# Last causal attention of a one-core kernel: the border of the maximum pass is added inside VectorE's maximum, and the weighing by value is issued in two halves

### What is the reference?

```python
qkv = jnp.einsum('bsd,ndh->bnsh', x, W_qkv)
q, k, v = jnp.split(qkv, 3, axis=-1)
scale = 1.0 / jnp.sqrt(head_dim)
attn = jnp.einsum('bnqh,bnkh->bnqk', q, k) * scale
mask = -10000000000.0 * (1.0 - jnp.tril(jnp.ones((S, S))))
attn = jax.nn.softmax(attn + mask, axis=-1)
out = jnp.einsum('bnqk,bnkh->bnqh', attn, v)
...
return jnp.einsum('bds,nhd->bsd', out, W_out)
```

### What was edited?

The second product of the maximum pass goes. Where a unit ends on the diagonal, VectorE's plain reduction is replaced by one instruction that adds a row of borders from SBUF to the scores, writes the sum back over them in PSUM, and takes the maximum; the other units keep the plain reduction, which no longer negates. The border tile is built once, on VectorE. The sign is turned when the maxima are written as bf16. The weighing of a block of keys is split: its first half (queries 0 to 511, which only the first four blocks of keys have) stays behind the second tile of the next block, its second half goes behind the third.

```diff
--- before.py
+++ after.py
@@ -41,6 +41,7 @@
 CLASSES = 4
 NEAR = (2, 2, 3, 8)
 RING = 3
+LOWEST = -3.0e38
 
 
 class Chain:
@@ -1275,12 +1276,14 @@
     shift = k.sb("shift", [P, 2, J, QUAD, ROWS], BF16)
     rows = k.sb("rows", [QUAD * ROWS, T], BF16)
     accS = k.sb("accS", [P, T])
+    barrier = k.sb("barrier", [P, BANK])
     loaded = S("loaded")
     parts_loaded = [S("parts_loaded") for _ in range(SETS)]
     rows_loaded = [S("rows_loaded") for _ in range(2)]
     nat_in_psum, nat_read, chain, shift_ready = S("nat_in_psum"), S("nat_read"), S("chain"), S("shift_ready")
     tile_in_psum, tile_read = S("tile_in_psum"), S("tile_read")
     weighed, acc_cleared, acc_copied = S("weighed"), S("acc_cleared"), S("acc_copied")
+    barrier_ready = S("barrier_ready")
     loads = [(identb[:], k.dram["identb"]), (later[:], k.dram["later"]), (gather[:], k.dram["gather"]),
              (kh[KSPLIT:FULL, :, :], k.dram["ones"])]
     acc = ps[:, 4 * BANK:6 * BANK]
@@ -1351,12 +1354,8 @@
                 if m >= 2:
                     pe.wait_ge(nat_read, m - 1)
                 to = ps[:, (6 + m % 2) * BANK:(6 + m % 2) * BANK + (c1 - c0) * P]
-                last = mm(to, qh[0:KSPLIT, held(g, h), r * P:(r + 1) * P], kh[0:KSPLIT, held(g, h), c0 * P:c1 * P],
-                          start=True, stop=True)
-                if c1 == r + 1:
-                    last = mm(to[:, (c1 - c0 - 1) * P:(c1 - c0) * P], identb[:], later[:], start=False, stop=True,
-                              skip_group_check=True)
-                last.then_inc(nat_in_psum, 1)
+                mm(to, qh[0:KSPLIT, held(g, h), r * P:(r + 1) * P], kh[0:KSPLIT, held(g, h), c0 * P:c1 * P],
+                   start=True, stop=True).then_inc(nat_in_psum, 1)
 
             def turn_rows(g):
 
@@ -1384,24 +1383,24 @@
                         last = mm(slot(t)[:, 0:P], later[:], identb[:], start=False, stop=True, skip_group_check=True)
                 last.then_inc(tile_in_psum, 1)
 
-            def weigh(g, c):
-
+            def weigh(g, c, half):
+
+                q0, q1 = max(half * BANK, c * P), (half + 1) * BANK
+                if q0 >= q1:
+                    return
                 pe.wait_ge(tile_read, tile_no(g, c, QUAD - 1) + 1)
                 if c == 0:
                     if g == 0:
                         pe.wait_ge(acc_cleared, 1)
                     else:
                         pe.wait_ge(acc_copied, g)
-                for half in range(2):
-                    q0, q1 = max(half * BANK, c * P), (half + 1) * BANK
-                    if q0 >= q1:
-                        continue
-                    for h in range(QUAD):
-                        at = ((g * QUAD + h) * J + c) * (HD + 1)
-                        last = mm(acc[32 * h:32 * h + HD + 1, q0:q1], v1[:, at:at + HD + 1],
-                                  pT[:, c % 2, h, q0 - c * P:q1 - c * P], start=(c == 0), stop=True,
-                                  skip_group_check=(c > 0), tile_position=(0, 32 * h))
-                last.then_inc(weighed, 1)
+                for h in range(QUAD):
+                    at = ((g * QUAD + h) * J + c) * (HD + 1)
+                    last = mm(acc[32 * h:32 * h + HD + 1, q0:q1], v1[:, at:at + HD + 1],
+                              pT[:, c % 2, h, q0 - c * P:q1 - c * P], start=(c == 0), stop=True,
+                              skip_group_check=(c > 0), tile_position=(0, 32 * h))
+                if half == 1:
+                    last.then_inc(weighed, 1)
 
             def turn_sums(g):
 
@@ -1425,15 +1424,15 @@
                         if c == 1 and h == 2 and g > 0:
                             turn_sums(g - 1)
                         scores(g, c, h)
-                        if h == 1 and (g > 0 or c > 0):
-                            weigh(*((g, c - 1) if c else (g - 1, J - 1)))
+                        if h in (1, 2) and (g > 0 or c > 0):
+                            weigh(*((g, c - 1) if c else (g - 1, J - 1)), h - 1)
                         if g + 2 < GROUPS:
                             for _ in range(BESIDE[c]):
                                 natural(g + 2, n)
                                 n += 1
                     if c == 0 and g + 1 < GROUPS:
                         turn_rows(g + 1)
-            weigh(GROUPS - 1, J - 1)
+            weigh(GROUPS - 1, J - 1, 1)
             turn_sums(GROUPS - 1)
 
         @block.vector
@@ -1441,6 +1440,11 @@
             link = Chain(dve, chain)
             v = nc.vector
             v.memset(acc, 0.0).then_inc(acc_cleared, 1)
+            v.memset(barrier[:], 0.0).then_inc(barrier_ready, 1)
+            dve.wait_ge(loaded, 16 * len(loads))
+            dve.wait_ge(barrier_ready, 1)
+            v.tensor_copy(barrier[:, BANK - P:BANK], later[:]).then_inc(barrier_ready, 1)
+            dve.wait_ge(barrier_ready, 2)
 
             def maximum(g, n):
 
@@ -1449,19 +1453,24 @@
                 m = g * QUAD * UNITS + n
                 to = second[:, h, r - J // 2:r - J // 2 + 1] if c0 else best[:, g % 2, h, r:r + 1]
                 dve.wait_ge(nat_in_psum, m + 1)
-                v.tensor_reduce(to, ps[:, (6 + m % 2) * BANK:(6 + m % 2) * BANK + (c1 - c0) * P], AX.X, ALU.max,
-                                negate=True).then_inc(nat_read, 1)
+                score = ps[:, (6 + m % 2) * BANK:(6 + m % 2) * BANK + (c1 - c0) * P]
+                if c1 == r + 1:
+                    v.tensor_tensor_reduce(score, score, barrier[:, BANK - (c1 - c0) * P:BANK], 1.0, LOWEST, ALU.add, ALU.max,
+                                           to).then_inc(nat_read, 1)
+                else:
+                    v.tensor_reduce(to, score, AX.X, ALU.max).then_inc(nat_read, 1)
 
             for g in range(GROUPS):
                 for n in range(QUAD * UNITS):
                     maximum(g, n)
                 dve.wait_ge(nat_read, (g + 1) * QUAD * UNITS)
-                link(v.tensor_tensor(best[:, g % 2, :, J // 2:J], best[:, g % 2, :, J // 2:J], second[:], ALU.min))
+                link(v.tensor_tensor(best[:, g % 2, :, J // 2:J], best[:, g % 2, :, J // 2:J], second[:], ALU.max))
                 mine = best[:, g % 2].rearrange("p h r -> p r h")
                 if g >= 2:
                     dve.wait_ge(tile_read, rows_no(g - 2) + 1)
-                link(v.tensor_copy(shift[:, g % 2, :, :, 0], mine))
-                v.tensor_tensor(shift[:, g % 2, :, :, 1], mine, shift[:, g % 2, :, :, 0], ALU.subtract).then_inc(shift_ready, 1)
+                link(v.tensor_scalar(shift[:, g % 2, :, :, 0], mine, -1.0, None, ALU.mult))
+                v.scalar_tensor_tensor(shift[:, g % 2, :, :, 1], mine, -1.0, shift[:, g % 2, :, :, 0], ALU.mult,
+                                       ALU.subtract).then_inc(shift_ready, 1)
 
         @block.scalar
         def _(act):
```

### Where does the old version spend its time?

One profiled execution on the slowest core, in us unless ns is written; L12 is line 12 of the kernel. 1 busy time (PEld: TensorE's weight loads), 2 busy tenths in 40 slices (PEclk: granted clock), 3 DMA queues, 4 the chain that ended last, 5 costly groups with the idle time before them and its releaser, 6 DMA issues. The chain is left out here.

```text
span 4609.5 us, 55629 instructions
## 1 busy us (share of the span) xinstructions
PE 2915.0 (63%) x14961; PEld 1541.1 (33%) x14961; DVE 3186.8 (69%) x7515; ACT 2267.2 (49%) x5558; POOL 1566.5 (34%) x3718
## 2 busy tenths in 40 slices
PE   3544466666544442666666676666666746999986
PEld 1233222322223230333334333433333422444433
DVE  4667697888977685777777777777774465666624
ACT  1111333343412114777777777777774211555553
POOL 0000173554620003665666656666663010000000
PEclk8767787888877665666666666666766765999987
DMA  1000000000000000000000000000000012222200
GB/s 46 0 0 0 14 0 0 0 0 0 0 0 0 16 24 22 15 15 15 17 16 15 15 16 17 15 15 16 18 12 24 2 49 50 32 32 32 32 1 20
DMA packets 60396, 71.20 MB, mean 15 GB/s; under 512 B 29396, under 2 KB 32788, under 8 KB 59796
## 3 DMA queue, kind: packets, MB, share of 16 engines
q1 hardware_dynamic: 60024, 67.32, 6.7%
HBM read 52.05 MB, written 14.68 MB: 14 GB/s over the span
## 5 line engine op out<-in xcount | busy, mean ns | idle before, releaser
L1963 ACT ACTIVATE unused<-score,point 128x256 uint8<-128x256 f32 (+7 forms) x1152 | 680.6, 593 | 18.2 <-POOL point L1688 17.9
L1974 ACT ACTIVATE pT<-banks 128x512 f32<-128x512 f32 (+3 forms) x768 | 365.0, 477 | 376.2 <-PE banks L1769 375.2
L767 POOL TENSOR_TENSOR gain<-du,b_now 128x1024 f32<-128x1024 f32 x128 | 413.0, 3246 | 215.6 <-DVE state L820 133.6
L129 POOL TENSOR_TENSOR rstd<-vare,minus_half 128x8 f32<-128x8 f32 x36 | 59.0, 1639 | 1184.3 <-DVE vare L121 1184.3
L919 PE MATMUL banks<-seen,ident 128*128 128x512 f32 x512 | 310.6, 740 | 208.2 <-DVE seen L826 208.2
L1832 DVE TENSOR_SCALAR_CACHE_REDUCE score<-banks 128x256 f32<-128x256 f32 (+3 forms) x992 | 424.8, 450 | 17.4 <-PE banks L1739 14.9
L1700 POOL TENSOR_TENSOR below<-score,pen 128x256 f32<-128x256 f32 (+7 forms) x512 | 421.0, 845 | 36.7 <-DVE pen L1862 24.6
L820 DVE TENSOR_TENSOR_SCAN state<-decay,gain 128x1024 f32<-128x1024 f32 x128 | 406.9, 3218 | 24.5 <-POOL gain L767 12.0
L1473 ACT ACTIVATE pT<-banks 128x256 f32<-128x256 f32 (+7 forms) x512 | 325.2, 651 | 195.8 <-PE banks L1382 119.8
L1452 DVE TENSOR_REDUCE best<-banks 128x1 f32<-128x512 f32 (+3 forms) x512 | 289.3, 587 | 190.7 <-PE banks L1354 94.7
L1766 PE MATMUL banks<-qh,kh 86*128 86x512 bf16 (+3 forms) x768 | 325.5, 425 | 138.8 <-ACT rows L1983 99.5
(11 more groups left out here) (326 smaller groups left out, 6532.9 us busy)
## 6 DMA issues: line engine op xcount, KB each, us to landing
qh<-q_parts SPq DMA_DIRECT2D x576, 16.0 KB
kh<-k_parts SPq DMA_DIRECT2D x576, 16.0 KB
qh<-q_parts SPq DMA_DIRECT2D x144, 64.0 KB
kh<-k_parts SPq DMA_DIRECT2D x144, 64.0 KB
q_parts<-qs SPq DMA_DIRECT2D x8, 768.0 KB, 3.8
k_parts<-ks SPq DMA_DIRECT2D x4, 768.0 KB, 3.8
pair_sums<-sums_now SPq DMA_DIRECT2D x64, 36.0 KB, 1.5
sums<-pair_sums SPq DMA_DIRECT2D x1, 2304.0 KB, 10.0
```

The lines of the kernel that those rows point to most:

```text
L767: nc.gpsimd.tensor_tensor(gain[:, c, :], du[:, c, :], b_now[:, slot, :], ALU.mult).then_inc(gain_ready, 1)
L1963: last = nc.scalar.activation(unused[:, at], score[i % BUFFERS][:, at], ACT.Sign, bias=bias[:, r:r + 1], accum_out=signs[:, i % CLASSES, r ...
L1974: nc.scalar.activation(pT[:, pT_at[u]:pT_at[u] + q1 - q0], slot(t)[:, 0:q1 - q0], ACT.Exp, scale=1.0 / SHRINK).then_inc(tile_read, 1)
```

### How fast was the old version?

| what | value |
|---|---|
| time, median of 3 | 4610.85 us (4607.99 to 4613.65) |
| profiled execution | 4611.64 us, span 4609.5 us |
| mean granted TensorE clock | 0.744 of full speed |
| TensorE busy (matmuls) | 2915.0 us, 63% of the span |
| VectorE busy | 3186.8 us, 69% |
| ScalarE busy | 2267.2 us, 49% |
| GpSimd busy | 1566.5 us, 34% |

### What was expected?

The prediction took TensorE to set the loop's order with no engine full. The split's 2 us less the border's 0.5 us a group, net 1.5 us over 14 groups, gave 21 us: 4590 us, between 4562 and 4625 us.

### Did it help?

The edit cost 0.91% of the run time.

The changed kernel takes 4653.52 us (median of 6, 4640.29 to 4658.38) against 4609.86 us of the kernel before (4607.99 to 4613.65): ratio 1.0091, 95% interval 1.0078 to 1.0104. It is slower by 44 us, and the time lies outside the predicted range.

What follows compares the result with a forecast made beforehand.

Steps and rivals of the forecast that it cites:

- The products: In the attention loop's TensorE: removing 512 border products, 0.06 us each, saves 1.9 us a group, about 27 us over 14 groups.
- VectorE's instruction: On 32 border units a group: the accumulator's read adds 0.08 us each to a 0.69 us body, 2.6 us a group.
- the border's move: From TensorE to VectorE: +0.08 us against -0.06 us between product and released bank, put at a loss of 0.5 us a group.
- The split: First four blocks of keys: one long VectorE stall becomes two shorter, 0.5 of 1.10 us back four times, 2 us a group.
- weighing the last four one tile later: Last four blocks of keys in a group: the weighing only moves by one tile, worth nothing.
- the forecast gain of 1.5 us a group: Whole change in the loop: 2 us from the split less 0.5 us for the border, 21 us over 14 groups.
- The strongest way to the other side: VectorE limits the loop: 0.15 us more on 448 units loses 67 us less 28 us, 4650 us; slower by over 0.2%: 0.23.

### Why was the prediction wrong?

**The main cause is TensorE's granted clock.** Before, the clock was 1.00 through groups 1 to 13 of the 16 (0 to 15) of the loop; in the changed kernel it is 0.89 on average over 490 us of them, with about 108 us at 1.2 GHz. Such a group took 37.70 us before; after, it takes 37.80 us where the clock stays up and up to 45.91 us where it falls. Of 48.6 us that these 13 groups got longer, 47.3 us lie in the groups with falls. With the 512 removed border products put back, and everything else as changed, the clock was 1.00 and the kernel took 4627.15 us instead of 4653.52 us, although a group then takes 0.88 us more than the changed kernel's at the full clock. The prediction had no term for the clock: it read 1.00 as a fact of the loop, not as something that the products helped to hold up. The trace of the kernel before had a sign of it: in the last two groups, which have no maximum pass at all and so none of its products, the clock fell to 0.81 and 0.79. The rows give the stretch, its length, the busy times of TensorE, its weight loads, VectorE, ScalarE and GpSimd, the granted clock, and what DMA moved.

```profile
4427.23:4463.04 35.81, 30.69 (x200) 11.93 (x200) 0.00 (x0) 21.53 (x36) 0.00 (x0) 0.81 0.00 1
4463.04:4494.87 31.83, 27.57 (x180) 9.00 (x180) 0.00 (x0) 18.18 (x33) 0.00 (x0) 0.79 0.00 1
```

**The missing products are not the whole of it.** The clock fell in groups 1 to 13 in every kernel without the products, and in none of the three that have them (the one before, the one with only the split, the changed one with the products put back). But without the products it fell little where another part of the change was left out too: to 0.98 and 4615.74 us with the weighing in one piece, to 0.97 and 4611.57 us with VectorE's plain maximum on 28 of 32 units. With the border moved and one half of the split kept it fell further: to 0.91 and 4635.65 us with only the first four blocks of keys weighed in two pieces, to 0.92 and 4641.17 us with only the last four weighed one tile later. So the 44 us took all three parts: the products gone, VectorE's longer instruction, and the split. The Trainium skill, "TensorE: Matmul & The Clock Gate", section "A second HAM failure mode: psum-queue depth-cycling", describes another kernel, in which TensorE idles briefly between groups of matmuls as it cycles through PSUM banks, so that its clock swings between the two levels. The changed kernel's trace looks like this, with two banks in turn and a product of 512 columns that takes 0.38 us just before a fall and 0.63 us just after; but the kernel before goes through the same two banks at a clock of 1.00, and no run here isolates the cycle.

**The products were priced as pure cost.** The prediction counted 0.06 us of TensorE for each product, 1.9 us a group and 27 us in all, as saved. At the full clock they were worth 0.88 us a group (38.68 us with them, 37.80 us without), about half of that: without them TensorE's busy time falls by 1.62 us a group (from 35.59 to 33.97 us), but its idle time rises by 0.74 us (from 3.09 to 3.83 us). Their other use, on the clock, was put at nothing.

**VectorE's instruction was overpriced.** The prediction gave it 0.08 us a unit, 2.6 us a group, and put the border's move at a loss of 0.5 us a group. With the move alone, the weighing left in one piece, a group took 37.32 us at the full clock, a gain of 0.38 us. The read of the accumulator is longer than the one it was taken from (0.14 against 0.082 us), but it runs beside the next instruction, and a unit of 512 holds the engine for at most 0.05 us more (0.60 to 0.65 against 0.60 us from start to start). The instruction on 32 units instead of the plain maximum cost 0.56 us a group (38.68 against 38.12 us, with the products and the split in both). The Trainium skill, "VectorE: DVE Perf Modes", section "Two Vector instructions with no wait between them", says that an operation that writes out its accumulator is two instructions; the trace shows both.

**The split had the wrong sign.** The prediction expected 2 us a group back from shorter stalls of VectorE, taking 0.5 of the 1.10 us that VectorE was idle behind one weighing of 1.26 us for each of the first four blocks of keys. That weighing is of the fourth block, whose first piece has only 128 of 640 queries, so the split leaves most of it in one piece. With the split alone, products and plain maximum kept, a group took 38.12 us at the full clock, 0.42 us more than before. With the border moved, weighing the first four blocks of keys in two pieces was worth nothing (37.38 against 37.32 us), and weighing the last four one tile later, which the prediction had called worth nothing, cost 0.44 us (37.76 us). So the forecast gain of 1.5 us a group fails at the full clock too: a group of the changed kernel is 0.10 us longer there.

**The strongest way to the other side had the time by luck.** It named 4650 us, close to the measured 4653.52 us, but by VectorE becoming the limit of the loop through an instruction 0.15 us longer. VectorE was busy for 26.77 of the 37.80 us of a group at the full clock, and these groups were only 0.10 us longer than before.

**What stays open.** Why either half of the split, without the products, turns a clock of 0.98 into 0.91 or 0.92 was not isolated, nor how VectorE's longer instruction adds to the falls. Groups of the very same work run with and without falls in one execution (in the changed kernel 37.80 and 45.91 us), and what decides between them was not found either. Whether redundant products placed elsewhere would hold the clock at less cost was not tried.

### What carries over to other kernels?

Before taking small matmuls out of a loop in which TensorE waits often, read the granted clock over the stages: where it is 1.00, the matmuls may be what keeps it there, and their removal can cost far more than they did. Look for a stage of the same kernel that already lacks them: here the last two groups had 0.81 and 0.79. Compare the time of one iteration at the full clock with that of the slow ones before looking for the cause in the instructions that were changed; here the former had moved by 0.10 us, the latter by up to 8 us. And price an accumulating VectorE instruction from start to start, not by adding the length of its accumulator's read.

### What did the runs show of the hardware that was not expected?

More work on TensorE made the kernel faster: 512 products added to the changed kernel took 26 us off it. A fall of the clock also outlasts the waits that came before it: in the changed kernel TensorE was busy for 2.42 of 3 us shortly before one, and then throughout the long tiles that followed at 1.2 GHz (3.00 of 3 us, twice). And the accumulator's read of 0.14 us behind VectorE's new instruction did not add up: a border unit of 512 held the engine for at most 0.05 us longer than a plain one.
